# Decoder layer on one core: VectorE copies both halves of the transposed queries and keys in cross attention; O^T's transposes and the output's product at the step's end

## The edit

TensorE transposes O^T of the pair at depth `vals` at the end of the same step, ahead of the maxima's transpose, and no longer at the start of the next step. The product with the output's weights goes from between slots 0 and 1 of a step to the end of the step before it, behind the maxima's transpose. The maxima's transpose goes to SS in place of B3. In cross attention VectorE copies the keys' half of QKT too, behind the queries' half and ahead of the aggregate of L832; ScalarE does so only in self attention.

```diff
-        B3m = B3[:, 0:64].bitcast(BF16)
+        SSm = SS[:, 0, 0, 0:64].bitcast(BF16)
...
 def rows():                                   # TensorE, pe_pair
-                    pe.wait_ge(pa["mT"].sem, pa["mT"].at(s - 2))
...
             if part != 1:
-                if tran is not None:
-                    pe.wait_ge(pa["OT"].sem, pa["OT"].at(2 * tran + 2))
-                    for c in range(4):
-                        mm = pe.transpose(B2[:, c * 128:(c + 1) * 128],
-                                          OT[:, c // 2, c % 2 * 128:(c % 2 + 1) * 128], id32[:])
-                    mm.then_inc(pa["OTt"].sem, 1)
                 slot(0)
...
-                if outp is not None:
-                    s = outp
-                    pe.wait_ge(pa["OTT"].sem, pa["OTT"].at(s + 1))
-                    pe.wait_ge(pa["took"].sem, pa["took"].at(s))
-                    for b in range(2):
-                        mm = pe.matmul(B3[:, b * 128:(b + 1) * 128], OTT[:, b, :], w_o[:, 2 if cross(-3) else 1, :],
-                                       start=True, stop=True)
-                    mm.then_inc(pa["wo"].sem, 1)
                 slot(1)
...
                     mm.then_inc(pa["qkB_ps"].sem, 1)
+                if vals is not None:
+                    pe.wait_ge(pa["OT"].sem, pa["OT"].at(2 * vals + 2))
+                    for c in range(4):
+                        mm = pe.transpose(B2[:, c * 128:(c + 1) * 128],
+                                          OT[:, c // 2, c % 2 * 128:(c % 2 + 1) * 128], id32[:])
+                    mm.then_inc(pa["OTt"].sem, 1)
                 if score is not None:
                     s = score
                     pe.wait_ge(pa["max"].sem, pa["max"].at(4 * s + 4))
-                    if outp is not None:
-                        pe.wait_ge(pa["took"].sem, pa["took"].at(outp + 1))
+                    pe.transpose(SSm, negm[:].rearrange("t j r -> t (j r)"), idb[:]).then_inc(pa["mT_ps"].sem, 1)
+                if tran is not None:
+                    s = tran
+                    pe.wait_ge(pa["OTT"].sem, pa["OTT"].at(s + 1))
+                    pe.wait_ge(pa["took"].sem, pa["took"].at(s))
                     if norm is not None:
                         pe.wait_ge(pa["xnT"].sem, pa["xnT"].at(norm + 1))
-                    pe.transpose(B3m, negm[:].rearrange("t j r -> t (j r)"), idb[:]).then_inc(pa["mT_ps"].sem, 1)
+                    for b in range(2):
+                        mm = pe.matmul(B3[:, b * 128:(b + 1) * 128], OTT[:, b, :], w_o[:, 2 if cross(-2) else 1, :],
+                                       start=True, stop=True)
+                    mm.then_inc(pa["wo"].sem, 1)
...
-                    act.activation(mT[:], B3m, ACT.Copy).then_inc(pa["mT"].sem, 1)
-                if proj is not None:
+                    act.activation(mT[:], SSm, ACT.Copy).then_inc(pa["mT"].sem, 1)
+                if proj is not None and not cross(2):
...
                                   B1[:].rearrange("r t g k -> r (t g k)")).then_inc(pa["qkA"].sem, 1)
+                if proj is not None and cross(2):      # VectorE, dve_pair
+                    v.wait_ge(pa["qkB_ps"].sem, pa["qkB_ps"].at(s + 1))
+                    v.wait_ge(pa["ST"].sem, pa["ST"].at(4 * s - 4))
+                    v.tensor_copy(QKT[:, p, 1].rearrange("r t g k -> r (t g k)"),
+                                  B0h.rearrange("r t g k -> r (t g k)")).then_inc(pa["qkB"].sem, 1)
                 if outp is not None:
                     s = outp
```

## What the kernel has to compute

```python
def mha(q_in, k_in, qW, wW, oW, mask=None):     # 16 heads of 8 channels; k serves as the values too
    q = (q_in @ qW).reshape(b, l, HEAD_DIM, N_HEADS)
    k = (k_in @ wW).reshape(b, m, HEAD_DIM, N_HEADS)
    s = jnp.einsum('bldn,bmdn->blmn', q, k)
    if mask is not None:
        s = jnp.where(mask, -1000000000.0, s)
    w = jax.nn.softmax(s / math.sqrt(HEAD_DIM), axis=2)
    return jnp.einsum('blmn,bmdn->bldn', w, k).reshape(b, l, HEAD_DIM * N_HEADS) @ oW
...
x = x + latent_attention(layernorm(x))
y = layernorm(x)
y = layer_norm(y + mha(y, y, q1W, w1W, o1W), g1, b1)            # self attention
y = layer_norm(y + mha(y, ctx, q2W, w2W, o2W, mask), g2, b2)    # cross attention, 120 keys
y = layer_norm(y + gelu(y @ ffW1 + ffb1) @ ffW2 + ffb2, g3, b3)
x = x + y
x = x + mixture_of_experts(layernorm(x))
```

## Where the time went without the edit

| what | value |
|---|---|
| time, median of 3 runs (lowest to highest) | 1323.87 us (1321.71 to 1325.39) |
| profiled execution, time / span | 1325.87 us / 1324.0 us |
| PE busy | 1206.6 us (91%) |
| DVE busy | 1145.4 us (87%) |
| ACT busy | 985.9 us (74%) |
| POOL busy | 712.2 us (54%) |
| granted TensorE clock, mean | 0.98 |

### Profiler output for the unedited kernel

How to read it: one execution, slowest core, us unless ns; L and a number is a source line. 1 busy time by engine, 2 the same in 40 slices (tenths; PEclk the granted TensorE clock), 3 DMA queues, 4 the chain that set the end, 5 groups by cost and what they waited for, 6 DMA issues and landing times.

```text
span 1324.0 us, 51199 instructions
## 1 busy us (share of the span) xinstructions
PE 1206.6 (91%) x19272; PEld 821.5 (62%) x19272; DVE 1145.4 (87%) x3001; ACT 985.9 (74%) x1912; POOL 712.2 (54%) x1258
## 2 busy tenths in 40 slices
PE   6999999977899998999999999998999988999998
PEld 4666667655677777777777777776455544444443
DVE  5999999976999999998888888885587888999997
ACT  3999999974888888888888888886444435666665
POOL 5555555522466666654443444435433425777776
PEclk8999999996999999999999999998999997999999
DMA  7200000000000000000000000000000000000000
GB/s 177 72 3 3 3 3 4 3 2 2 3 3 3 2 3 2 3 7 14 18 15 17 14 14 17 14 11 3 0 1 0 0 1 10 19 21 21 19 20 23
DMA packets 26107, 18.92 MB, mean 14 GB/s; under 512 B 3904, under 2 KB 23344, under 8 KB 25904
## 3 DMA queue, kind: packets, MB, share of 16 engines
q1 hardware_dynamic: 25024, 15.83, 4.4%
q10 hardware_dynamic: 880, 0.17, 0.1%
HBM read 11.80 MB, written 4.19 MB: 12 GB/s over the span
## 4 chain that ended last, share of the span: by engine, by line
PE 44%; issue 19%; POOL 19%; DVE 10%; ACT 5%; POOLq 1%; DVEq 1%; DMA 0%; ACTq 0%; SPq 0%
PE SS L1199 4%; PE PB L1205 4%; PE B L1008 4%; PE B L1199 4%; PE SS L986 4%; PE SS L1205 4%; DVE negm L747 3%; PE PB L262 3%; PE PB L582 2%; ACT QKT L735 2%; PE B L563 2%; POOL r L892 2%; POOL rstd L467 2%; POOL rstdc L845 2%; DVE QKT L824 2%
## 5 line engine op out<-in xcount | busy, mean ns | idle before, releaser
L747 DVE TENSOR_REDUCE negm<-SS 128x8 bf16<-128x1024 f32 (+1 forms) x256 | 302.2, 1180 | 36.9 <-PE SS L520 35.1
L884 POOL TENSOR_TENSOR r<-r,mvc 128x256 f32<-128x256 f32 x64 | 39.2, 613 | 216.6 <-DVE mvc L832 216.6
L528 PE MATMUL SS<-mT,sel 32*128 32x128 bf16 (+1 forms) x2048 | 150.9, 223 | 0.4 <-ACT T L664 0.4
L532 PE MATMUL SS<-QKT 32*128 32x128 f16 (+1 forms) x2048 | 143.6, 216 | 0.0
L520 PE MATMUL SS<-QKT 32*128 32x128 f16 (+1 forms) x2048 | 100.9, 215 | 18.3 <-DVE negm L747 11.5
L532 PEld LDWEIGHTS SS<-QKT 32*128 32x128 f16 (+1 forms) x2048 | 110.1, 112 | 0.1
L1240 POOL TENSOR_TENSOR P<-P 128x512 f32<-128x512 f32 x64 | 81.0, 1266 | 51.7 <-ACT P L1225 51.7
L528 PEld LDWEIGHTS SS<-mT,sel 32*128 32x128 bf16 (+1 forms) x2048 | 106.4, 111 | 1.8 <-ACT T L664 1.0
L520 PEld LDWEIGHTS SS<-QKT 32*128 32x128 f16 x2048 | 71.9, 92 | 46.3 <-DVE negm L747 30.7
L1225 ACT ACTIVATE P<-B,gate 128x128 f32<-128x128 f32 x256 | 69.7, 384 | 35.8 <-PE B L1199 35.8
L1225 ACT ACTIVATE P<-SS,gate 128x128 f32<-128x128 f32 x256 | 69.5, 381 | 24.6 <-PE SS L1199 22.5
(11 more groups left out here) (220 smaller groups left out, 3762.5 us busy)
## 6 DMA issues: line engine op xcount, KB each, us to landing
out_dram<-O SPq DMA_DIRECT2D x64, 64.0 KB, 1.5
cx<-in_ctx SPq DMA_DIRECT2D x32, 120.0 KB, 2.1
mask_rows<-in_mask_Bx1xS2x_bk SPq DMA_DIRECT2D x1, 960.0 KB, 11.1
X<-in_x SPq DMA_DIRECT2D x2, 256.0 KB, 3.1
w_f<-in_L_xattn_ffW SPq DMA_DIRECT2D x2, 256.0 KB, 3.1
gb<-in_L_xattn_g SPq DMA_DIRECT2D x3, 64.0 KB, 5.0
gb<-in_L_xattn_b SPq DMA_DIRECT2D x3, 64.0 KB, 5.3
id<-in_c_ident SPq DMA_DIRECT2D x1, 64.0 KB, 1.9
```

What stands on the lines that cost most here:

```text
L528: pe.matmul(SS[0:nkt, 2 + j % 2, h, :], sel[r, NG * bt + h, 0:nkt], mT[r, :], start=True, stop=False)
L532: mm = pe.matmul(SS[0:nkt, 2 + j % 2, h, :], QKT[r, p, bt, 1, h, 0:nkt], QKT[r, p, bt, 0, h, :], start=False, stop=True)
L747: v.tensor_reduce(negm[:, 2 * u:2 * u + 2, NG * b:NG * b + NG], SS[:, 0:2, :, 0:nk], AX, ALU.max, negate=True).then_inc(pa["max"].sem, 1)
```

## Expected

It took cross attention to be bound by a loop through VectorE and GpSimd, not by one busy engine. The sum was 1323.9 + 18.6 - 1.5 = 1341 us, range 1328 to 1350 us.

## Measured

Slower: a run takes 1.5% more time than it did.

The changed kernel takes 1343.84 us (median of 4 runs, 1340.52 to 1346.26) beside 1324.63 us before (4 runs): a ratio of 1.0146, 95% interval 1.0124 to 1.0169. It is slower by 19.2 us.

The account below looks back on a forecast made before the run.

Parts of the forecast that it names:

- a loop VectorE, GpSimd, TensorE, VectorE: Cross-attention steps: aggregate, GpSimd's normalization and row copy, TensorE's scores, VectorE's work, next aggregate; one turn takes 9.65 us.
- 0.60 us a turn: Cross attention: the keys' copy, put on VectorE ahead of the aggregate, lengthens each turn by 0.60 us.
- about 31 turns: Cross attention: number of loop turns that the added copy was said to lengthen.
- 18.6 us of loss: Cross attention: 0.60 us in each of about 31 turns, added to the kernel's time.
- ending VectorE's wait for the output's product: Cross attention: gives nothing back, since VectorE then only waits longer for the rows.
- 1.5 us saved in the self-attention steps: Self attention: the product leaves the loop, O^T's transposes take back about as much; 0.05 us in some 30 steps.
- the 0.05 us a step: Self attention: estimated net saving per step, after O^T's transposes push ScalarE's copy back.
- The way to the other side that it named: Self steps gain 14 us, cross steps lose only 0.2 us a turn, 6 us; 1316 us; chance of faster 0.07.
- The swap in the self-attention steps: Self attention: the output's product leaves the stretch; O^T's transposes, now ahead of the maxima's transpose, delay ScalarE's copy.
- The product's 0.46 us: Self attention: length of the output's product in the loop through ScalarE's copy and the projections.

## Review

### Why the prediction was right

The main cause is shown: the keys' copy on VectorE stood ahead of the aggregate that GpSimd's normalization waits for, and lengthened a loop of one turn a pair from 9.65 to 10.25 us. The copy alone, added to the kernel before (1324.06 us), took 1342.57 us; the changed kernel with the same copy one instruction group later on VectorE, behind the aggregate, took 1324.69 us.

- The prediction held that cross attention is bound by a loop VectorE, GpSimd, TensorE, VectorE, and by no engine's load. That is right. With the copy moved behind the aggregate VectorE was busier (149.83 us of 170 instead of 142.22) and the kernel 19 us faster.
- It priced the copy at 0.60 us a turn, by the distance from the queries' copy to the aggregate. The keys' copy takes just that, 775.17 - 774.57 us. It counted about 31 turns, and 31 turns are longer in the trace; it forecast 18.6 us of loss where the copy alone measured 18.5. In the trace after, beside that before, these 31 turns grew by 16.8 us, 0.54 each, less than 0.60: before, some turns were 9.9 us long and not 9.65, which made the mean of 20 turns 9.72 us; after, all of these 20 are 10.25 or 10.26. So the longer loop covered waits that had lengthened single turns before. In one of those, of 9.98 us, VectorE waits 0.31 us for the last slot's scores, and the chain of waits leads there through an exponential of ScalarE (1.12 us); the others were not followed. Beside the kernel with the keys' copy back on ScalarE, whose turns were more even (9.67 us), the 31 turns grew by 18.1 us, 0.58 each.
- It held that ending VectorE's wait for the output's product gives nothing in cross attention. Right: 14.4 us of that wait in 170 went, and VectorE's waits for scores rose from 13.4 to 28.4 us; with the keys' copy back on ScalarE they were 27.7 us and the turn still 9.67 us, so the new order alone had moved the wait.
- It estimated 1.5 us saved in the self-attention steps: the product leaves their loop, and O^T's transposes come into it. They took 9.28 us a turn after and 9.24 before, no gain. With the keys' copy left on ScalarE and all else of the change kept, the kernel took 1324.46 us beside 1324.06 us, with an interval from 1.1 us less to 1.5 us more: TensorE's new order as a whole is worth nothing here, and the term was off by about 2 us. None of its rows gave the length of the transposes, so the 0.05 us a step was a guess; without it the sum would be 1342.5 us, nearer to what came.
- The way to the other side that it named, 14 us won in self attention and a copy half hidden in the 0.4 us that TensorE waited for the rows, did not happen: a wait inside the loop is not room for more work in the loop. That wait grew to 0.94 us, by 0.54 us, as much as the turns grew.

The swap in the self-attention steps came as described, but with more. The product's 0.46 us is gone from the chain of waits behind the projections, and the transposes (PE B L632, a line of the kernel after) stand in it ahead of ScalarE's copy (QKT). From the chain of a self-attention step after:

```profile
543.81 0.45 PE PB L623 x8
544.26 0.44 PE B L632 x4
...
545.06 1.03 ACT QKT L734
546.22 1.12 PE PB L575 x4
...
548.59 1.05 ACT T L666
```

In the kernel before, the same chain goes on from the product through GpSimd's normalization:

```profile
543.90 0.72 POOL rstd L845
544.76 0.62 POOL xn L859
```

After the change GpSimd no longer appears in it: the chain goes through ScalarE's exponentials (L666) and VectorE's maxima, and a turn takes almost as long. The prediction did not foresee this other loop; which of the two kept the time, it or the transposes, was not tested.

VectorE is the faster engine for the keys' copy: 0.68 us for 128 x 1024 values of type f16 out of PSUM, where ScalarE took 1.02 us for its half of the same size in the kernel before. The Trainium skill, "VectorE: DVE Perf Modes", section on the TRN2 errata, gives 120 + FD/Accel cycles at 0.96 GHz for VectorE and 172 + FD/Accel at 1.2 GHz for ScalarE from PSUM (FD is the elements per partition, Accel the factor of the mode); an estimate from that page, with a factor of 2 on VectorE and 1 on ScalarE, is 0.66 and 1.00 us, and the trace agrees within 4%. The Trainium skill, "Perfetto Trace Analysis", section "Optimizing Scalar/DVE Operations", says that VectorE is faster where one of its 2x or 4x modes is available, and that moving work to ScalarE may make sense when VectorE is saturated. The trace agrees with the first half, 0.68 us against 1.02. On the second half the measurement decides: VectorE was busy 140.54 us of 170 before, not saturated, and the shorter copy still cost 18.5 us, because it left an engine that was outside the loop for a place inside it.

### What to carry to other kernels

When engines work in program order and wait for each other once per step, look for the loop that closes in one step's time, and price an added instruction by whether it stands in that loop. The cheaper engine is the wrong place if the instruction there stands ahead of the one that another engine waits for; the result that another engine waits for goes first and copies that nobody waits for yet go behind it. A loop that is shortened soon hands over to the next: here moving one copy out of it, behind the aggregate, paid 0.60 us a turn and moving a second one 0.11 us.

### What the runs showed of the hardware

One thing had not been expected. In GpSimd's part of the loop the reciprocal square root of two numbers per partition takes longer than a subtraction over 256; GpSimd's timeline after:

```profile
775.49 0.61 POOL L888 TENSOR_TENSOR r<-r,mvc 128x256 f32<-128x256 f32 x1 [5.42 <-DVE mvc L836]
...
776.38 0.73 POOL L849 TENSOR_TENSOR rstdc<-vepsc,neghalf 128x2 f32<-128x2 f32 x1
```

The power of 2 elements per partition took 0.73 us, the subtraction of 256 took 0.61 us, and both stand in the loop that sets the time of cross attention. Later in the same trace the power of 4 elements per partition (L957) took 1.03 us; an estimate from the two is 0.15 us for each further element.
